# Indirect transfers in pairs, paced by layer 0's experts, and a routing chain five places later, in a two-layer transformer kernel

### What does this kernel compute?

```python
# layer 0: softmax attention with 16 heads, then an FFN in which each expert chooses tokens
g, m = top_k(softmax(x @ gate_w.T).T, k=128)      # per batch: 8 experts, 128 tokens each
h = gelu(x[m] @ w1[e]) @ w2[e]
out = zeros.at[m].add(g * h)
# layer 1: linear attention (elu + 1 features), then an FFN in which each token chooses 2 of 8 experts
topk_w, topk_idx = top_k(softmax(flat @ gate_W), 2)   # normalised to a sum of 1
out = 0.5 * gelu(flat @ shared_W + shared_b)
out += combine[:, e] * (gelu(flat @ W1[e] + b1[e]) @ W2[e] + b2[e])   # for each e
out = layernorm(out) * gamma + beta
```

### Which lines change?

On GpSimd the indirect transfers no longer go out eight in a row. `pace(e)` makes the queue wait until the product of expert `e - 1` of layer 0 has been saved, and one or two transfers stand behind each such wait: in a stage, four of the eight sends of the batch before (4 and 5, 6, 7), then the eight gathers (0, 1, 2 and 3, 4 and 5, 6 and 7), then the first four sends of the stage's own batch. The number of transfers is the same. `spread_f` stays at the end of the stage, but `norm_f` and the two instructions that fill `hrow` (now `shift_rows`) go into the next stage. Four additions of 128 columns become one of 512 columns. On the three other engines the routing chain moves about five places down, and a few attention functions by one or two.

```diff
+            def gather(m, experts):
                 pool.wait_ge(rowof_ready, m + 1)
                 settle(pool)
-                for e in range(E):
+                for e in experts:
...
+            def send(b, which):
+                pool.wait_ge(slot_ready, b + 1)
+                pool.wait_ge(row_ready, b + 1)
+                settle(pool)
+                for n in which:
+                    k, t = n // NT, n % NT
+                    nc.gpsimd.indirect_dma_start(
...
+                def pace(e):
+                    if it.ffn:
+                        pool.wait_ge(y0_ready, E * nn + e)
+                def gathers(*experts):
+                    if it.ffn_next:
+                        gather(nn + 1, experts)
+                def send_rest(*which):
+                    if it.route and not (isinstance(b, int) and b == 0):
+                        send(b - 1, which)
+                def spread_b():
+                    pool.wait_ge(mvb_done, nxt + 1)
+                    pool.wait_ge(xhb_ready, nxt)
...
+                def shift_rows():
+                    pool.wait_ge(xhf_ready, b + 1)
+                    pool.wait_ge(mod_f_in, 16)
+                    settle(pool)
+                    nc.gpsimd.tensor_tensor(xh_f[:], xh_f[:], over_tokens(mod_f[:, 0, b, :]), ALU.mult
+                                            ).then_inc(hf_step, 1)
+                    pool.wait_ge(hf_step, b + 1)
+                    pool.wait_ge(sent, SENDS * b)
+                    settle(pool)
+                    nc.gpsimd.tensor_tensor(hrow[:, 0, :, 0:D], xh_f[:], over_tokens(mod_f[:, 1, b, :]), ALU.add
+                                            ).then_inc(hf_ready, 1)
...
+                pace(0)
+                send_rest(4, 5)
+                pace(1)
+                send_rest(6)
+                if it.attn:
+                    spread_b()
+                send_rest(7)
+                pace(2)
+                gathers(0)
+                if it.route:
+                    shift_rows()
+                gathers(1)
+                pace(3)
+                gathers(2, 3)
+                if it.attn:
+                    add_bias()
+                pace(4)
+                gathers(4, 5)
+                if it.attn:
+                    gate_wo()
+                    add_q()
+                pace(5)
+                gathers(6, 7)
+                pace(6)
+                if it.route:
+                    send(b, (0, 1))
+                pace(7)
+                if it.route:
+                    send(b, (2, 3))
+                if it.attn:
+                    spread_f()
+                if it.route and isinstance(b, int) and b == B - 1:
+                    send(b, (4, 5, 6, 7))
```

On ScalarE:

```diff
-                    for q, f in ((10, shift_1), (12, save_latent), (13, q_positive), (16, exp_qk), (16, save_v1),
-                                 (25, save_attT1)):
+                    for q, f in ((10, shift_1), (12, save_latent), (13, q_positive), (16, exp_qk), (18, save_v1),
+                                 (26, save_attT1)):
...
-                    for q, f in ((6, save_hTf), (11, exp_router), (15, gelu_shared), (18, save_combT)):
+                    for q, f in ((11, save_hTf), (16, exp_router), (17, gelu_shared), (22, save_combT)):
```

On VectorE, where `norm_f` now reads batch `b` instead of `nxt`:

```diff
-                                 (20, mask_context), (23, divide), (28, residual_1), (31, norm_f)):
+                                 (20, mask_context), (23, divide), (28, residual_1)):
...
-                    for q, f in ((8, shift_logits), (11, shared), (12, best_two), (13, combine), (16, fill_rows),
-                                 (19, find_slots), (21, start_base)):
+                    for q, f in ((1, norm_f), (14, shift_logits), (15, shared), (18, best_two), (18, combine),
+                                 (20, fill_rows), (24, find_slots), (25, start_base)):
```

On TensorE:

```diff
-                    for q, f in ((9, norm1_T), (11, latents), (12, queries), (14, keys), (15, values), (19, contexts),
-                                 (22, attend), (24, att_T), (26, project_o)):
+                    for q, f in ((9, norm1_T), (11, latents), (12, queries), (13, keys), (17, values), (19, contexts),
+                                 (22, attend), (25, att_T), (27, project_o)):
...
-                    for q, f in ((5, norm2_T), (7, logits), (8, shared), (16, comb_T), (18, ranks), (20, biases)):
+                    for q, f in ((10, norm2_T), (13, logits), (14, shared), (21, comb_T), (23, ranks), (24, biases)):
```

More of the change, by code:

```diff
@@ L1241, in _ @@
             pool.wait_ge(consts, 5)
-            def gather(m):
+            def gather(m, experts):
                 pool.wait_ge(rowof_ready, m + 1)
                 settle(pool)
-                for e in range(E):
+                for e in experts:
                     nc.gpsimd.indirect_dma_start(
@@ L1252, in gather, with spread_of @@
                     ).then_inc(xg_in[e // 4], 16)
-            def spread_of(step, done, mv, rs, ready, bb):
+            def send(b, which):
[5 more added lines that the diff above has]
+                    nc.gpsimd.indirect_dma_start(
+                        out=scratch["rows"].ap(),
+                        out_offset=bass.IndirectOffsetOnAxis(ap=slot[:, k, t:t + 1], axis=0),
+                        in_=hrow[:, k, t, :], in_offset=None).then_inc(sent, 16)
+            def spread_of(step, mv, rs, ready, bb):
                 nc.gpsimd.tensor_scalar(rs[:, 0, :], mv[:, :, 1], EPS, None, ALU.add).then_inc(step, 1)
@@ L1260, in iteration @@
                 b, nxt, nn = it.own, it.own + 1, it.own + 2
-                if it.ffn and not it.attn:
-                    gather(0)
-                if it.attn:
+                def pace(e):
[8 more added lines that the diff above has]
+                def spread_b():
                     pool.wait_ge(mvb_done, nxt + 1)
@@ L1266, in iteration, with add_bias @@
                     settle(pool)
[L1267 to L1270, removed]
+                    spread_of(rb_step, mv_b, rs_b, rsb_ready, nxt)
+                def shift_rows():
[9 more added lines that the diff above has]
+                                            ).then_inc(hf_ready, 1)
+                def add_bias():
                     pool.wait_ge(xhb_ready, nxt + 1)
@@ L1273, in iteration, with gate_wo @@
                     settle(pool)
[L1274 to L1277, removed]
+                    nc.gpsimd.tensor_tensor(x_all[:, nxt], x_all[:, nxt], over_tokens(gate_att1[:, 1, nxt, :]),
+                                            ALU.add).then_inc(xb1_ready, 1)
+                def gate_wo():
                     pool.wait_ge(o1_filled, nxt)
@@ L1281, in iteration, with add_q @@
                                             ).then_inc(wo1g_ready, 1)
+                def add_q():
                     pool.wait_ge(qexp_ready, nxt + 1)
@@ L1284, in iteration, with spread_f @@
                     nc.gpsimd.tensor_tensor(q_exp[:], q_exp[:], q_pos[:], ALU.add).then_inc(qphi_ready, 1)
[L1285 to L1295, removed]
+                def spread_f():
                     pool.wait_ge(mvf_done, nxt + 1)
@@ L1298, in iteration @@
                     settle(pool)
[L1299 to L1309, removed]
+                    spread_of(rf_step, mv_f, rs_f, rsf_ready, nxt)
+                if it.ffn and not it.attn:
+                    gather(0, range(E))
+                pace(0)
[31 more added lines that the diff above has]
+                    send(b, (4, 5, 6, 7))
             pipeline(iteration)
@@ L1525, in norm_f @@
                 def norm_f():
-                    dve.wait_ge(rsf_ready, nxt + 1)
-                    dve.wait_ge(hf_ready, nxt)
+                    dve.wait_ge(rsf_ready, b + 1)
+                    dve.wait_ge(hf_ready, b)
                     settle(dve)
                     for t in range(NT):
-                        last = nc.vector.tensor_scalar(xh_f[:, t, :], x_all[:, nxt, t, :], mv_f[:, t, 0:1],
+                        last = nc.vector.tensor_scalar(xh_f[:, t, :], x_all[:, b, t, :], mv_f[:, t, 0:1],
                                                        rs_f[:, 1, t:t + 1], ALU.subtract, ALU.mult)
```

### What does the profiler show before the change?

How to read it: one execution, slowest core, us unless ns; L and a number is a source line. 1 busy time by engine, 2 the same in 40 slices (tenths; PEclk the granted TensorE clock), 3 DMA queues, 4 the chain that set the end, 5 groups by cost and what they waited for, 6 DMA issues and landing times.

```text
span 1234.5 us, 21242 instructions
## 1 busy us (share of the span) xinstructions
PE 1006.8 (82%) x6249; PEld 637.5 (52%) x6249; DVE 758.7 (61%) x1912; ACT 578.9 (47%) x1225; POOL 442.2 (36%) x625
## 2 busy tenths in 40 slices
PE   4699999999999999940789788788887828999854
PEld 3132334333333333320778778677776628999821
DVE  3668887877787888493567454463555444666433
ACT  1057676766676767720233342432432315666511
POOL 4030414131313131212243454543534334666532
PEclk9579999999999999975889889898998558999976
DMA  4432515050505152006500000100000102222132
GB/s 122 134 129 56 163 32 182 13 183 12 181 12 183 37 157 82 15 9 206 220 18 12 24 19 20 33 18 18 24 12 18 52 16 57 65 70 64 46 128 77
DMA packets 55491, 90.11 MB, mean 73 GB/s; under 512 B 9367, under 2 KB 40513, under 8 KB 54748
## 3 DMA queue, kind: packets, MB, share of 16 engines
q1 hardware_dynamic: 45788, 58.68, 16.3%
q0 software_dynamic: 9600, 30.24, 6.8%
HBM read 49.62 MB, written 39.30 MB: 72 GB/s over the span
## 4 chain that ended last, share of the span: by engine, by line
PE 33%; issue 5%; DVE 4%; ACT 3%; another core or an unknown queue 3%; DMA 3%; POOL 2%; SPq 0%; ACTq 0%; DVEq 0%; POOLq 0%
PE a L2018 6%; PE a L1839 5%; PE tb L1848 4%; PE a L1858 4%; PE b_ L2027 3%; PE a L2027 2%; PE c L1812 2%; PE b_ L1812 2%; DMA w<-back_dram 1%; PE b_ L1807 1%; PE b_ L1902 1%; ACT L1406 1%; PE b_ L1910 1%; POOL rows_dram L1291 1%
## 5 line engine op out<-in xcount | busy, mean ns | idle before, releaser
L615 DVE TENSOR_REDUCE nmax<-ps_s 128x1 f32<-128x512 f32 x512 | 324.8, 683 | 87.7 <-PE ps_s L781 86.5
L509 ACT ACTIVATE p_ring<-ps_t 128x512 f32<-128x512 f32 x512 | 287.1, 597 | 140.9 <-PE ps_t L792 134.9
L781 PE MATMUL ps_s<-k_stack,q_stack 72*128 72x512 bf16 x512 | 206.4, 405 | 20.6 <-DMA q_stack<-q_parts_dram 16.1
L792 PE MATMUL ps_t<-q_stack,k_stack 75*128 75x512 bf16 x512 | 198.6, 390 | 6.9 <-ACT p_ring L509 3.9
L803 PE MATMUL ps_av<-p_ring,v_ext 128*32 128x512 f32 x1024 | 138.8, 615 | 0.0
L781 PEld LDWEIGHTS ps_s<-k_stack,q_stack 72*128 72x128 bf16 x512 | 51.0, 100 | 168.3 <-DVE nmax L615 102.9
L1362 ACT ACTIVATE hid<-a 128x512 f32<-128x512 f32 x64 | 38.2, 597 | 159.3 <-PE a L1839 100.2
L1454 ACT ACTIVATE w<-a,wtile 128x128 f32<-128x128 f32 x288 | 82.1, 368 | 49.5 <-PE a L2018 49.5
L1318 POOL DMA_INDIRECT back_dram<-w,target x72 | 83.9, 1165 | 57.7 <-DVE w L1769 37.2
L792 PEld LDWEIGHTS ps_t<-q_stack,k_stack 75*128 75x128 bf16 x512 | 49.9, 98 | 85.3 <-ACT p_ring L509 62.8
L1291 POOL DMA_INDIRECT rows_dram<-hrow,slot x64 | 62.6, 979 | 70.4 <-DVE slot L1677 52.0
(11 more groups left out here) (282 smaller groups left out, 1537.3 us busy)
## 6 DMA issues: line engine op xcount, KB each, us to landing
rows_dram<-wmod POOLq DMA_DIRECT2D x8, 2145.0 KB, 7.8
k_stack<-k_parts_dram SPq DMA_DIRECT2D x32, 288.0 KB
q_stack<-q_parts_dram SPq DMA_DIRECT2D x32, 288.0 KB
q_parts_dram<-q_parts SPq DMA_DIRECT2D x40, 128.0 KB, 2.4
xt<-rows_dram SPq DMA_DIRECT2D x72, 65.0 KB
wall<-in_wall SPq DMA_DIRECT2D x1, 4112.0 KB
w<-back_dram SPq DMA_DIRECT2D x8, 512.0 KB, 3.9
k_parts_dram<-k_parts SPq DMA_DIRECT2D x24, 128.0 KB, 2.3
```

The lines of the kernel that those rows point to most:

```text
L509: nc.scalar.activation(probs[:, u % RING, :], ps_t[u % TBANKS][:], ACT.Exp, scale=HD ** -0.5).then_inc(exp_done, 1)
L615: nc.vector.tensor_reduce(nmax[:, js, n:n + 1], ps_s[u % SBANKS][:], AX.X, ALU.max, negate=True).then_inc(max_done, 1)
L781: nc.tensor.matmul(ps_s[u % SBANKS][:], q_stack[par][0:STACK, h, quarter(t)], k_stack[par][0:STACK, h, :], start=True, stop=True).then_inc ...
L792: nc.tensor.matmul(ps_t[u % TBANKS][:], k_stack[par][0:STACK + PARTS, h, quarter(t)], q_stack[par][0:STACK + PARTS, h, :], start=True, sto ...
```

### How fast was the old version?

| | us |
|---|---|
| median of three runs | 1231.72 |
| profiled execution, device time | 1236.17 |
| its span, first to last instruction | 1234.5 |
| TensorE busy in the span | 1006.8 |
| mean granted TensorE clock | 0.881 |

### What did the forecast say?

TensorE, busy for 1006.8 of 1234.5 us, was taken as the bound, with time to win where it idles or runs slowly. Gains of 4.7 + 4.6 + 31.5 + 4.7 - 6.6 = 38.9 from 1231.7 gave 1193, range 1180 to 1207.

### What happened to the run time?

Change in run time: -3.4%.

The median fell from 1232.56 us (10 runs, 1229.65 to 1239.12) to 1190.51 us (10 runs, 1188.44 to 1196.87): a ratio of 0.966, interval 0.963 to 0.968. 1193 was forecast. Some 5.9 of the 51.2 lie ahead of the change: the first gather is issued at 566.4 us instead of 572.4, after code that both kernels share.

A forecast was written before the change was run, and what follows sets the result against it.

The forecast's parts named there:

- The transfers hold TensorE's results: In full stages, a run of transfers holds back TensorE's semaphores until it is down; breaking runs up removes 7.0 us of stalls.
- the rival by which the transfers aren't the cause: Both stalls stay in full stages and the new waits add 3.5 us: 51.6 a stage, 1251 in all; chance 0.06.
- Runs of three and four: What such runs of transfers still cost a full stage: 0.7 us, the part of a run of four behind 5.4 us.
- the sign: If right, the GELU starts within 0.3 us of its `hidden0`, save near runs of three or four.
- the rival of short runs: Short runs hold results too, so about half of the stalls and clock loss stays: 1216 us; chance 0.16.
- The new waits: TensorE waits in each full stage: 1.0 us at `norm1_T` for `norm_b`, 2.5 at `norm2_T` for `hrow`.
- my own steps: GpSimd's queue after `spread_b` ends at 6.9: send 7, gather 0, multiply, add, 1.27 us each, filling `hrow` at 12.05.
- The clock: TensorE's low clock in a full stage: 5.4 us lost before, 2.5 after, bounds 0 and 5.4.
- The work term: TensorE's work in a full stage at full clock: 34.8 us.
- The ends: Pipeline ends: stages -2, -1 and 5 gain 4.7, 4.6 and 4.7 us; stages 6 and 7 lose 3.0 and 3.6.
- where I had named seven: A sign of being right: seven microseconds more from the last statistics to the tile loop.
- The sum: Total gain of 38.9 us: 4.7 + 4.6 + 31.5 (five full stages) + 4.7 - 6.6.

The follow-up runs named there:

- old_pairs: Kernel before with only GpSimd's gathers and sends broken up into pairs, the other engines' order kept: 1198.0 us against 1236.1, ratio 0.970.
- run7: Changed kernel with gathers 1 to 7 put back into one run: 1212.2 us, ratio 0.981 to the kernel before.
- plain_16: Kernel before with each batch's eight indirect gathers made sixteen plain transfers of 64 columns, fixed rows, from GpSimd: 1218.6 us against 1244.6, one run.
- rows_apart: rows_first with `spread_f` put between sends 2 and 3, breaking the run of four: 1167.3 us, ratio 0.937 to the kernel before.
- The run of five: Changed kernel with gathers 1 to 5 put back into one run: 1191.6 us, ratio 0.966 to the kernel before.
- rows_first: Changed kernel with the fill of `hrow` ahead of the transfers and a semaphore for each half of the sends: 1167.5 us, ratio 0.945 to the kernel before.

### Why was the prediction right, and where it wasn't?

*The transfers hold TensorE's results: right, and narrower than I put it.* The stall beside the sends fell with the runs (old_pairs), a run of seven brought one back (run7), and beside pairs and threes results are at most 0.3 us late. But "a run of transfers" was too wide: plain ones don't do it, not sixteen in 8.65 us (plain_16), indirect ones do. So the rival by which the transfers aren't the cause falls. The rule of the Trainium skill that I had set beside it ("SBUF — State Buffer", section "Who interferes with whom"), that a DMA never contends with a compute engine, agrees with the plain transfers here, at most 0.3 us late, and the indirect ones, up to 5.1, go against it.

*Runs of three and four: 0.7 predicted, 0.6 measured* in the wait for `xin` (1.63 for 1.0), and it goes with the run (rows_apart). That the size fits is luck. I took the part of the run that lies behind 5.4 us from its start, as if nothing were held earlier; but the transposes that `xin` waits for end 5.2 us after the start (766.86 to 772.04) and come 0.8 late, and beside the same run a `hidden0` that ends 3.0 us after the start (769.82) has its GELU 0.6 late (770.45), where I had named 0.3 as the sign. The run of five cost TensorE nothing, which speaks against the rival of short runs; the six of old_pairs, four and two with a pause of 0.7 us, speak for a part of it.

*The new waits.* At `norm2_T` 2.5 predicted, 2.53 to 2.64 measured, in four of the five full stages; my own steps, four of 1.27 from 6.9, give 11.98 and not 12.05, so 2.4. rows_first shows that the wait was a cost: without it a full stage is 2.5 shorter, its share of low clock included. At `norm1_T` 1.0 predicted; 0.72 to 0.90 measured beside those four, and 2.3 in the two stages where `norm2_T` has no wait.

*The clock: the step that failed.* I put its loss before at 5.4 us a stage, and after at 2.5. Measured after: three stages of five at 0.96 with 3.4 us of low clock each, so 1.7 lost, 1.0 a stage on average. And the 5.4 was too much: it counted all time at the lower clock as if TensorE had worked through it. A stage at 1.00 has TensorE busy for 36.17 us, so of the 40.17 in stage 2 only 4.0 was loss. The work term was 1.4 too small, the clock term 1.5 too large, and they cancel: 36.2 + 5.1 + 1.0 = 42.3, where 43.0 was forecast and 42.2 measured.

*The ends.* From the first gather on, stage -2 gave back 2.8 us (48.7 to 45.9; 4.7 predicted), and stage -1 gave 6.5 (4.6 predicted): I had discounted a gain that came whole, as old_pairs and run7 show from both sides (36.8 and 42.9). Stage 5 and the tail gained 1.7 together, where 4.7 less 6.6, so a loss of 1.9, was forecast. In the tail the step that I had worked out was too short: from the last statistics (930.80 + 0.31) to the full `hrow` (940.40 + 1.26) 10.55 us in place of 9.3. From the same statistics to the tile loop's first matmul the tail is 5.0 us longer (34.0 to 39.0), where I had named seven. And one I had not seen: in stage 6 TensorE stands at `norm1_T` for 8.63 us, before it comes to `norm2_T`, where I had put the loss. The timeline of the tail:

```profile
900.84 0.96 POOL L1261 DMA_INDIRECT rows_dram<-hrow,slot  x1 [0.30 <-issue]
901.83 0.24 POOL L1267 TENSOR_SCALAR rs_b<-mv_b 128x4 f32<-128x4 f32 x1
...
906.19 1.12 PE L1861 MATMUL b_<-ident,xh_b 128*128 128x128 f32 x4 [8.63 <-DVE xh_b L1575]
...
940.40 1.26 POOL L1302 TENSOR_TENSOR hrow<-xh_f,mod_f 128x512 f32<-128x512 f32 x1 [0.17 <-DMA rows_dram<-hrow,slot]
941.72 1.12 PE L1861 MATMUL c<-ident,hrow 128*128 128x128 f32 x4 [13.14 <-POOL hrow L1302]
```

`spread_b` starts straight after send 6: it had stood behind it. That the tail still lost only 3.7 by its windows goes with TensorE's clock there, 0.60 instead of 0.52, and 5.1 us less busy time; I didn't test it.

*The sum.* 38.9 predicted, 46.2 between the two traces from the first gather to the tile loop (2.8 + 6.5 + 35.2 + 1.7), 42.1 between the medians. Term by term, the gain was forecast 1.9 too large in stage -2 and too small elsewhere: by 1.9 in stage -1, 3.7 in the full stages and 3.6 behind them. That 1193 lies 2.5 from the median is thus in part luck: the two traces stand further apart than the medians do.

### What carries over to other kernels?

Where a result of TensorE is known late with an idle label that names no engine, look at what GpSimd's queue issues at that time, and whether the indirect transfers come in a run; break it up, with more than the 0.7 us that old_pairs has between some of its groups, or use plain transfers where the rows lie together. What is moved behind a transfer on an in-order queue pays for each transfer ahead of it: put the step that another engine waits for first. And an experiment that adds work to space things out must be read from the trace, as the spacer can cost what it was to measure.

### What did the runs show of the hardware?

Not expected:

- A run of indirect transfers from GpSimd, 1.27 us apart, leaves TensorE's results unseen by the other engines: up to 5.1 us late beside eight in the kernel before, 3.4 beside seven, 0.7 beside five, 1.7 beside four in the changed kernel and 2.5 beside old_pairs' groups of four and two, at most 0.3 beside the changed kernel's runs of three or fewer. The late ones near a run's end are seen about when its last transfer lands (802.5 for 802.3 before, 728.5 for 728.4 in run7, 755.6 for 755.7 in run5). As many plain transfers of the same bytes, or sixteen of half the bytes, do nothing of the kind (at most 0.3).
- Waits of 2.5 us didn't always bring TensorE's clock down: the stage from 732.4 on has waits of 1.63, 0.87 and 2.53 us and a granted clock of 1.00.
- Three additions of 128x256 on GpSimd beside VectorE made four of its instructions take 3.53 us in place of 1.16.

What stays open is why the indirect form does it. The plain transfers read rows that lie one behind the other and the indirect ones picked rows, and that wasn't separated from the form; nor was a run of gathers from one of sends in the changed order.
